# Attention value product in column tiles of 32, masks from 64 rows, and scores requested step by step, in a fused transformer block

**Trace summary.** How to read it: one execution, slowest core, us unless ns; L and a number is a source line. 1 busy time by engine, 2 the same in 40 slices (tenths; PEclk the granted TensorE clock), 3 DMA queues, 4 the chain that set the end, 5 groups by cost and what they waited for, 6 DMA issues and landing times.

```text
span 2021.4 us, 33025 instructions; the slowest of 8 cores (2004.6 to 2021.4 us)
## 1 busy us (share of the span) xinstructions
PE 1891.7 (94%) x9732; PEld 820.8 (41%) x9732; DVE 1054.2 (52%) x1828; ACT 930.5 (46%) x1092; POOL 417.1 (21%) x471
## 2 busy tenths in 40 slices
PE   4999999989898999889899999999999999999998
PEld 1333333333333333333344444444444444444443
DVE  3677878887868886777632423324233242331203
ACT  1567777878666887788742030220302203022130
POOL 1121112222323443232421111101111021110000
PEclk9999999999999999999999999999999999999999
DMA  8242234346233335322431321212212121120101
GB/s 141 70 101 65 77 81 104 85 109 143 92 78 93 98 94 131 109 71 67 148 126 63 104 73 63 84 56 101 74 63 83 61 97 53 63 73 32 63 1 63
DMA packets 86554, 169.51 MB, mean 84 GB/s; under 512 B 14448, under 2 KB 55664, under 8 KB 84720
## 3 DMA queue, kind: packets, MB, share of 16 engines
q1 hardware_dynamic: 79904, 144.32, 22.2%
q0 software_dynamic: 6480, 23.07, 7.0%
HBM read 127.49 MB, written 46.14 MB: 86 GB/s over the span
## 4 chain that ended last, share of the span: by engine, by line
PE 77%; DVE 6%; issue 6%; ACT 5%; DMA 4%; SPq 2%; POOL 0%; DVEq 0%; ACTq 0%; POOLq 0%
PE psS L1031 22%; PE psP L1055 19%; PE psP L1014 9%; PE psF L929 7%; PE psS L991 6%; PE psF L966 5%; ACT AR L1077 4%; PE psF L937 4%; DMA AR<-AR 3%; PE psF L1055 3%; SPq L735 2%; DVE AR L1216 2%; PE psS L1000 2%; DVE AR L1212 2%; DVE AR L1130 1%
## 5 line engine op out<-in xcount | busy, mean ns | idle before, releaser
L1077 ACT ACTIVATE AR<-psS,cols 128x1024 bf16<-128x1024 f32 (+3 forms) x640 | 593.9, 981 | 207.1 <-PE psS L991 104.3
L1111 ACT ACTIVATE AR<-psS,b1s,a 128x512 bf16<-128x512 f32 x256 | 198.7, 777 | 734.6 <-PE psS L1031 734.6
L1031 PE MATMUL psS<-AR 128*128 128x512 bf16 x2048 | 458.7, 379 | 1.2 <-DVE AR L1298 1.2
L1055 PE MATMUL psP<-AR 128*128 128x512 fp8e4 x1792 | 391.3, 379 | 0.0
L1014 PE MATMUL psP<-AR 128*128 128x512 bf16 (+3 forms) x1280 | 293.8, 356 | 16.0 <-DVE AR L1216 14.3
L929 PE MATMUL psF<-AR 128*128 128x512 bf16 x1024 | 267.3, 387 | 28.2 <-DMA AR<-wkp 17.0
L1031 PEld LDWEIGHTS psS<-AR 128*128 128x128 fp8e4 x2048 | 198.0, 98 | 230.1 <-issue 1.9
L1055 PEld LDWEIGHTS psP<-AR 128*128 128x128 bf16 x1792 | 174.5, 98 | 212.0 <-issue 5.1
L991 PE MATMUL psS<-AR 64*128 64x512 bf16 (+3 forms) x1280 | 204.9, 353 | 50.2 <-ACT AR L1077 39.6
L1306 DVE TENSOR_TENSOR AR<-psP,AR 128x1024 f32<-128x1024 f32 x28 | 34.3, 1225 | 366.2 <-PE psP L1055 366.2
L1014 PEld LDWEIGHTS psP<-AR 128*128 128x128 bf16 x1280 | 108.4, 99 | 140.0 <-issue 74.6
(11 more groups left out here) (73 smaller groups left out, 1618.1 us busy)
## 6 DMA issues: line engine op xcount, KB each, us to landing
AR<-AR SPq DMA_DIRECT2D x512, 32.0 KB, 1.9
AR<-w1p SPq DMA_DIRECT2D x32, 512.0 KB, 4.0
AR<-w2p SPq DMA_DIRECT2D x32, 512.0 KB, 4.0
AR<-xs SPq DMA_DIRECT2D x32, 512.0 KB, 4.1
x_d<-AR SPq DMA_DIRECT2D x32, 512.0 KB, 2.6
AR<-x_d SPq DMA_DIRECT2D x32, 512.0 KB, 3.7
y<-AR SPq DMA_DIRECT2D x32, 512.0 KB, 2.6
AR<-xp POOLq DMA_DIRECT2D x8, 1024.0 KB, 12.1
```

Source lines behind the costliest of these rows:

```text
L1031: mm = e.matmul(psS[:, (fc % 4) * 512:(fc % 4 + 1) * 512], bw1[:, dc, fc * 128:(fc + 1) * 128], src[:, :, dc, :], start=(dc == 0), stop=(d ...
L1055: mm = e.matmul(ps[:, hf * 512:(hf + 1) * 512], h_fm[c][:, j * 128:(j + 1) * 128], bw2[c // 8][:, c % 8, hf * 512:(hf + 1) * 512], start=( ...
L1077: e.activation(pt[n % NPT].rearrange("p (e q) -> p e q", q=512)[:, :, c0:512], psS[:, o:o + 1024].rearrange("p (e q) -> p e q", q=512)[:, ...
L1111: e.activation(h_fm[fc], psS[:, (fc % 4) * 512:(fc % 4 + 1) * 512], AF.Gelu, bias=b1s[:, fc:fc + 1], scale=a1[:, fc:fc + 1]).then_inc(SEM[ ...
```

**Old kernel.**

| | before |
|---|---|
| time, median of 3 runs | 2027.12 us (2022.06 to 2033.67) |
| profiled execution: time, span of its slowest core | 2022.97 us, 2021.4 us |
| PE (TensorE matmul) busy | 1891.7 us, 94% |
| DVE (VectorE) busy | 1054.2 us, 52% |
| ACT (ScalarE) busy | 930.5 us, 46% |
| exp (L1077), 640 of them | 593.9 us |
| value matmuls (L1014), 1280 | 293.8 us |
| score matmuls (L991), 1280 | 204.9 us |
| last score matmul starts | 1013.3 us |

**Computes.**

```python
Q, K, V = (split_heads(x @ W.T) for W in (Wq, Wk, Wv))   # (B, 16, S, 64)
Q, K = rope(Q), rope(K)
logits = (Q @ K^T) / sqrt(64); logits = where(causal, logits, -inf)
a = softmax(logits) @ V
x = layernorm(x + merge_heads(a) @ Wo.T)
h = gelu(x @ bw1.T + b1)        # bw1 = mean|w1| per row * sign(w1), hidden 4096
x = layernorm(x + h @ bw2.T + b2)   # bw2 likewise
```

**Modification.**

- The value matmuls of a step become four, each with 32 stationary columns of V in a column tile of its own, into one bank (`psN`); the denominators come from matmuls with 32 columns of ones into the other bank (`psD`). From the second query block on, the two steps of a value event use different column tiles there, and VectorE adds the halves.
- The eviction of a group becomes one operation for the numerator (`num`) and three (two in the first query block) for the denominator (`dsum`).
- The mask is added by four matmuls of 64 columns on 64 rows each, in the tiling of the scores, in place of two of 128 columns on 128 rows.
- There are eight probability tiles for four, and V tiles are 512 columns wide for 768.
- The planner asks for scores one step at a time, when the exp two steps back has ended, and picks the next event of TensorE by its time plus a bias (`bias`). Some of its other numbers change.
- A constant matrix of ones is set later, and the rows of `Wo` are permuted to fit the new order of head dimensions.

```diff
 NPT = 4
+NPT = 8
 ...
 MM = 220.0
-EARLY = 450.0
-QD = 25
-SLACK = {"B": 1200, "N": 500}
-V0 = 10
-VS = 7
+MASK = 60.0
+B_SCORE, B_STAY, B_MANY, B_ONE, B_FILL = 211.0, 248.0, -151.0, -83.0, 43.0
+QD = 27
+SLACK = {"B": 1913, "N": 1259}
+V0 = 15
+VS = 6
 SWITCH = 115.0
 ...
-            if n:
-                need += [(("exp", n - 2), 0), (("exp", n - 1), EARLY)]
+            if n >= 2:
+                need.append((("exp", n - 2), 0))
             if all(x in ended for x, _ in need):
-                found.append((max([self.t] + [ended[x] - d for x, d in need]), 0, "scores"))
+                at = max([self.t] + [ended[x] - d for x, d in need])
+                found.append((at + self.bias("scores", 64), 0, "scores", at))
         n = self.n_pv
-        if n < self.n_score:
+        if n + 1 < self.n_score:
             P, Ts, k = STEPS[n]
-            need = [(("exp", n), 0), (("exp", n + 1), 0)]
+            need = [(("exp", n), 0), (("exp", n + 1), MM)]
             if P % 4 == 0 and k >= 4 * Ts:
                 need += [(("v_evict", ("V", P // 8, P // 4 % 2, k + j)), 0) for j in range(2)]
             if k == 0 and n:
                 g = P * NBLK + Ts - 1
-                need.append((("num", g), 0))
+                need += [(("num", g), 0), (("dsum", g), 2 * MM)]
             if all(x in ended for x, _ in need):
-                found.append((max([self.t] + [ended[x] - d for x, d in need]), 1, "pv"))
+                at = max([self.t] + [ended[x] - d for x, d in need])
+                found.append((at + self.bias("pv", 32), 1, "pv", at))
         f = self.fill_choice()
         if f is not None:
-            found.append((f[0], 2, f[3]))
-        return min(found, key=lambda x: x[:2]) if found else None
+            found.append((f[0] + self.bias("fill", 32 if f[3][0] == "N" else 128), 2, f[3], f[0]))
+        if not found:
+            return None
+        x = min(found, key=lambda x: x[:2])
+        return x[3], x[1], x[2]
+
+    def bias(self, kind, mode):
+        cost = SWITCH if mode != self.mode else 0.0
+        if kind == "scores":
+            return cost - B_SCORE
+        if kind == "pv":
+            ready = sum(("exp", self.n_pv + 2 * i + 1) in self.ended and self.ended[("exp", self.n_pv + 2 * i + 1)] <= self.t
+                        for i in range(4) if self.n_pv + 2 * i + 1 < NST)
+            if self.mode == 32:
+                return cost - B_STAY
+            return cost - (B_MANY if ready >= 2 or self.n_score - self.n_pv >= NPT else B_ONE)
+        return cost - (B_FILL if mode == self.mode else 0.0)
 ...
     def scores(self, n):
-        self.n_score += 2
+        self.n_score += 1
         self.to_mode(64)
         self.emit("scores", n)
         P, Ts, k = STEPS[n]
-        ends = []
 ...
+        self.t += step_cols(n) * MM / 512 + (MASK if k >= 4 * Ts else 0)
         self.over(("scores", n), self.t)
 ...
-        for m in (n, n + 1):
-            self.emit("pv", m)
-            self.t += 2 * step_cols(m) * MM / 512
+        self.to_mode(32)
+        self.emit("pv", n)
+        P, Ts, k = STEPS[n]
+        if n and k == 0:
+            self.t = max(self.t, self.ended[("dsum", P * NBLK + Ts - 1)] - 2 * MM)
+        a, b = step_cols(n), step_cols(n + 1)
+        self.t += (a + b + (a + b if Ts == 0 else max(a, b))) * MM / 512
         self.over(("pv", n), self.t)
-        P, Ts, k = STEPS[n + 1]
         if n + 1 == last_step(P, Ts):
             g = P * NBLK + Ts
             self.over(("grouped", g), self.t + UNIT_LAG)
             old = [("att", g - 2)] if g >= 2 else []
 ...
             elif what == "scores":
-                P, Ts, k0 = STEPS[ev[1]]
-                banded = k0 >= 4 * Ts
-                if k0 == 0:
+                n = ev[1]
+                P, Ts, k = STEPS[n]
+                banded = k >= 4 * Ts
+                c0 = max(0, k - 4 * Ts) * 128
+                if k == 0:
                     e.wait_ge(SEM["rope"], qk_no[("K", P, Ts)] + 1)
-                for n in (ev[1], ev[1] + 1):
+                if n >= 2:
+                    e.wait_ge(SEM["prob"], n - 1)
+                for eh in range(2):
+                    r = slice(64 * eh, 64 * eh + 64)
+                    o = (n % 2) * 1024 + eh * 512
+                    mm = e.matmul(psS[:, o + c0:o + 512], k_fm[P % 2][r, k * 128:(k + 1) * 128],
+                                  q_fm[P % 2][r, Ts * 512 + c0:(Ts + 1) * 512],
+                                  start=True, stop=not banded)
+                for q in range(2 if banded else 0):
+                    for eh in range(2):
+                        r = slice(64 * eh, 64 * eh + 64)
+                        o = (n % 2) * 1024 + eh * 512 + c0 + 64 * q
+                        mm = e.matmul(psS[:, o:o + 64], maskt[r, 128 * q:128 * q + 128],
+                                      maskt[r, 256:320], start=False, stop=(q == 1))
+                mm.then_inc(SEM["score"], 1)
+            elif what == "pv":
+                n0 = ev[1]
+                P, Ts, k0 = STEPS[n0]
+                g = P * NBLK + Ts
+                if k0 == 0 and g > 0:
+                    e.wait_ge(SEM["num_ev"], g)
+                for n in (n0, n0 + 1):
                     k = STEPS[n][2]
                     c0 = max(0, k - 4 * Ts) * 128
-                    if n >= 2:
-                        e.wait_ge(SEM["prob"], n - 1)
+                    e.wait_ge(SEM["prob"], n + 1)
+                    if P % 4 == 0 and k >= 4 * Ts:
+                        e.wait_ge(SEM["v_ev"], v_no[("V", P // 8, P // 4 % 2, k)] + 1)
+                    vt = v_tile(P // 4 % 2, k)[:, (P % 4) * 128:(P % 4) * 128 + 128]
+                    for q in range(4):
+                        eh, c = q % 2, 64 * (q % 2) + 32 * (q // 2)
+                        mm = e.matmul(psN[32 * q:32 * q + 32, c0:512], vt[:, c:c + 32],
+                                      pt[n % NPT][:, eh * 512 + c0:(eh + 1) * 512],
+                                      start=(k == 0), stop=(k == 4 * Ts + 3))
+                if k0 == 0 and g > 0:
+                    e.wait_ge(SEM["den_ev"], 3 * g)
+                for n in (n0, n0 + 1):
+                    k = STEPS[n][2]
+                    c0 = max(0, k - 4 * Ts) * 128
                     for eh in range(2):
-                        r = slice(64 * eh, 64 * eh + 64)
-                        o = (n % 2) * 1024 + eh * 512
-                        mm = e.matmul(psS[:, o + c0:o + 512], k_fm[P % 2][r, k * 128:(k + 1) * 128],
-                                      q_fm[P % 2][r, Ts * 512 + c0:(Ts + 1) * 512],
-                                      start=True, stop=not banded)
-                    if not banded:
-                        mm.then_inc(SEM["score"], 1)
-                for n in (ev[1], ev[1] + 1):
-                    if banded:
-                        for eh in range(2):
-                            o = (n % 2) * 1024 + eh * 512 + (STEPS[n][2] - 4 * Ts) * 128
-                            mm = e.matmul(psS[:, o:o + 128], ident, maskt, start=False, stop=True)
-                        mm.then_inc(SEM["score"], 1)
-            elif what == "pv":
-                n = ev[1]
-                P, Ts, k = STEPS[n]
-                g = P * NBLK + Ts
-                c0 = max(0, k - 4 * Ts) * 128
-                e.wait_ge(SEM["prob"], n + 1)
-                if P % 4 == 0 and k >= 4 * Ts:
-                    e.wait_ge(SEM["v_ev"], v_no[("V", P // 8, P // 4 % 2, k)] + 1)
-                if k == 0 and g > 0:
-                    e.wait_ge(SEM["num_ev"], 4 * g)
-                vt = v_tile(P // 4 % 2, k)[:, (P % 4) * 192:(P % 4) * 192 + 192]
-                for eh in range(2):
-                    mm = e.matmul(psP[:, eh * 512 + c0:(eh + 1) * 512],
-                                  vt[:, eh * 64:eh * 64 + 128],
-                                  pt[n % NPT][:, eh * 512 + c0:(eh + 1) * 512],
-                                  start=(k == 0), stop=(k == 4 * Ts + 3))
-                mm.then_inc(SEM["pv"], 1)
+                        q = eh if Ts == 0 else 2 * (n % 2) + eh
+                        mm = e.matmul(psD[32 * q:32 * q + 32, c0:512], onesb[:, 0:32],
+                                      pt[n % NPT][:, eh * 512 + c0:(eh + 1) * 512],
+                                      start=(k == 0 or Ts > 0 and k == 1),
+                                      stop=(k == 4 * Ts + 3 or Ts > 0 and k == 4 * Ts + 2))
+                mm.then_inc(SEM["pv"], 2)
 ...
@@ -1195,26 +1222,30 @@
                 u = ev[1]
                 s, h, t = u[1:]
                 e.wait_ge(SEM["fill_done"], units[u] + 1)
 ...
+                e.tensor_copy(v_tile(h, t), bank(u)).then_inc(SEM["v_ev"], 1)
             elif what == "num":
                 g = ev[1]
                 e.wait_ge(SEM["pv"], last_step(g // NBLK, g % NBLK) + 1)
                 if g >= 2:
                     e.wait_ge(SEM["att"], g - 1)
-                for eh in range(2):
-                    r = slice(64 * eh, 64 * eh + 64)
```

(109 more changed lines are left out.)

**Predicted.** TensorE was taken to lead in attention (busy 181 of 200 us), with VectorE and ScalarE and it waiting for each other in turn. 51 + 14 + 10 + 10 - 45 = 40 us off gives 1987 us, range 1945 to 2045 us.

**After the run.** The edit saved 1.6% of the run time.

The changed kernel took 1994.78 us (median of 4 runs, 1991.83 to 1996.76) against 2027.51 us before. The ratio is 0.9837, 95% interval 0.9805 to 0.9868: 33 us off, where 40 were forecast. The profiled execution took 1991.83 us, with a span of 1990.2 us.

A forecast was written before the change was run, and what follows sets the result against it.

The forecast's parts named there:

- the prediction's own prices: For TensorE in attention: about 0.11 us per change of tiling and 0.213 us per value matmul of 512 columns.
- Four tiles in the time of one: Value matmuls in attention: four column tiles of 32 run in one matmul's time, as two do, so three slots replace four.
- The rival in which the weight load of each short matmul delays the set: Value matmuls: own weight loads add 0.08 us to each of some 960 sets, 77 us; any slowdown over 0.5% had 0.19.
- 51 us of columns: Value matmuls in attention: moving columns fall from 34,816 to 27,136 for each of 16 head pairs, 51 us off.
- Whatever attention gains or loses reaches the end in full: Behind attention TensorE is busy without a gap, so any change in attention's time was to show fully in the total.
- 14 us of masks: Masks in attention: a pair's 0.23 us halves, in the tiling of the scores; 128 pairs, about 14 us off.
- 10 us from shorter evictions: Next group's value matmuls wait 14.3 us for the long eviction; numerators then wait for one operation, some 10 us off.
- 10 us less wait of TensorE for exps: Scores in attention wait 25 us for exp; eight tiles and earlier requests may save 10 us of it.
- About 640 changes of tiling, 400 more, 45 us: TensorE's changes of tiling: about 640 before, some 400 more from separate value tiling and single scores, about 45 us added.
- the earlier requests: Asking for scores earlier in attention, which together with eight tiles may save 10 of their 25 us wait for exp.

**Why the prediction was right, and where its sum was not.**

The prediction said 1987 us with a range of 1945 to 2045 us; the kernel took 1994.8 us, faster as forecast. The mechanism was right: TensorE does less in attention. The closeness of the sum was in part luck, as two of its errors cancel (below).

**The cause.** The column tiles of 32 made the kernel faster. In a kernel with the changed order of work, eight tiles, masks and evictions, but with value products of 128 stationary columns and as many moving columns as before (it leaves out the second head's numerator), the time was 2022.4 us against 2025.1 us before (ratio 0.9995), where the changed kernel has 0.9837: 32 of the 33 us are gone. TensorE was busy 894 us of attention in that kernel and 845 us in the changed one, at about the same idle time (89 and 93 us).

**The sum against the trace.** The forecast of 40 us off was 20 us less work for TensorE (51 for columns, 14 for masks, less 45 for changes of tiling) and 20 us less waiting (10 for evictions, 10 for exps). Measured from 40 us to the end of attention, TensorE's work fell by 35.5 us and its idle time by 2 us, and the part behind attention grew by 6: 31 us in the profiled executions, 33 in the medians. With the 280 changes of tiling that were really added, the prediction's own prices give 51 + 14 - 31 = 34 us of work. So the prices per column and per change were good. The changes were taken 14 us too high and the idle time that would go 18 us too high, and these nearly cancel.

**Four tiles in the time of one: right.** The prediction took this from two column tiles that ran side by side before. In the changed kernel eight such matmuls of 512 columns take 0.44 us and four take 0.22 us until the next ones start, so a set of four takes 0.22 us. The rival in which the weight load of each short matmul delays the set (2064 us) didn't come: a load of 32 columns took 98 ns, one of 128 columns 99 ns, and the twelve of a pair, 1.2 us in all, went by within its 0.66 us. The Trainium skill (TensorEngine Tiling (Array Packing), Tiling Modes, Key Properties) says that tiles load and multiply independently of each other; this trace agrees, with the 0.22 us for a set.

**51 us of columns: right as TensorE's work, too large in the total.** With 128 stationary columns put back into the changed kernel it took 32 us more, where 51 us of columns less 3 us for 31 fewer changes of tiling would be 48. "Whatever attention gains or loses reaches the end in full" was the step that failed. Of the 16 us that didn't reach the end, TensorE's idle time in attention took up 4 us and the gap before the feed-forward part, which closed, 4.9 us. Work also crosses the border: attention ended 44.5 us later and the feed-forward part took 9.6 us less, of which four units of the output projection, moved from one to the other, make about 7 us; that by itself costs and gains nothing. The rest of the 16 us isn't accounted for.

**14 us of masks: right as work, and more hangs on them.** A step's masks take 0.05 us and a pair's 0.10, for 0.23 before. With the masks of before put back into the changed kernel it took 2007.1 us, 16 us more, although that also needs 167 more changes of tiling, 18 us. Masks and changes together are 32 us by the prediction's prices, so half of it was absorbed.

**10 us from shorter evictions: the wait fell as said, a gain in time isn't shown.** The value matmuls' wait for an eviction fell from 14.3 to 1.8 us. TensorE's idle time in attention fell by 2 us only, so other waits took its place, and no run had the new evictions alone.

**10 us less wait of TensorE for exps: wrong.** All score matmuls together waited 39.6 us for exps before and 54.1 us after. The help is on ScalarE, whose waits in front of exps fell from 207 to 168 us, but that didn't reach TensorE, whose idle time as a whole stayed (94.7 and 92.7 us).

**About 640 changes of tiling, 400 more, 45 us: too high.** There were 753, and there are 280 more, about 31 us, because value products are gathered: 134 visits to them. Without the biases that gather them there were 306 visits and 308 changes more still, and the kernel took 2043.7 us, 54 us more than the changed one. The Trainium skill (TensorEngine Tiling (Array Packing), Tiling Modes, Key Properties) states that a change of tiling mode drains TensorE. The traces agree that a change costs time, 0.11 us each: in the kernel before, two concurrent matmuls of 512 columns (part of the norm bounds) took 0.33 us until the first matmul in another tiling, where a set takes 0.22 us in the changed kernel when the next matmuls have the same tiling.

**Taken too lightly: the eight tiles.** The prediction gave them and the earlier requests 10 us in one term. They are a condition of the new order: with four the kernel took 2084.3 us, 93 us more, as exps waited 235 us for a tile in place of 63. And with column tiles, short masks and new evictions but the order and the four tiles of before it took 2008.6 us, 18 us more than the changed kernel. Its TensorE did as little work (843 us), and of its 20 us more idle time 15.6 us are one stall in which VectorE waited for a late transfer. So the new order and the eight tiles gave 18 of the 33 us here, but how much of that an old order with this one transfer placed otherwise would have had is open. Without column tiles, order and eight tiles gave nothing (0.9995).

**What to carry to other kernels.**

When narrow products share a stationary matrix with ones, four column tiles run in the time of one matmul (0.22 us here), but every visit to that tiling costs changes of tiling (0.11 us each here), so price the kernel by columns and by visits. Gathering visits needs buffers: count how many tiles the producer fills while products are held back, before choosing the order. Count the changes from the order of events rather than guessing, and don't book a wait that goes as a gain in time until the engine's idle time as a whole has fallen. When a run loses more than the work explains, look first for a single long wait in its trace.

**What the runs showed of the hardware.**

TensorE's granted clock was lower where it idled most over all of attention, but not stretch by stretch. The changed kernel with four probability tiles, windows view in steps of 50 us:

```profile
250.00:300.00 50.00, 44.43 (x377) 17.47 (x377) 34.72 (x72) 32.86 (x38) 9.21 (x11) 0.97 0.37 93
300.00:350.00 50.00, 41.41 (x388) 16.70 (x391) 35.96 (x59) 40.19 (x46) 7.34 (x10) 0.86 0.29 77
350.00:400.00 50.00, 40.33 (x416) 16.25 (x408) 40.48 (x77) 40.02 (x47) 9.51 (x13) 0.97 0.31 91
400.00:450.00 50.00, 42.05 (x398) 17.35 (x399) 37.31 (x75) 42.51 (x49) 12.79 (x14) 0.86 0.28 79
```

Two stretches have 0.86, which means that a part of them ran at 1.2 in place of 2.4 GHz. But the stretch with the most idle time (350 to 400 us, 9.7 us) kept 0.97, so the sum of idle time doesn't foretell it. From 40 us to the end of attention the clock was 0.95 with four probability tiles (158 us idle) and 0.97 after the change (93 us idle), but 0.98 before, at 95 us idle. On attention's 940 to 980 us each hundredth is a loss of up to 9 or 10 us, an estimate from these windows. That the clock caused the gap of 8 us between forecast and result was not tested.
